# Edge counts with two nodes packed in one column, the first product in fp32, and one-hots made in another order

### What does this kernel compute?

```python
def gnn0(x, edge_index, weight, bias):
    support = x @ weight
    adj = zeros((n, n)).at[src, dst].set(1.0) + eye(n)
    d = rsqrt(adj.sum(axis=1, keepdims=True))
    return (d * adj * d.T) @ support + bias

def gnn1(x, src, dst, edge_weight, gamma, beta, cheb_W, cheb_b, lin_W, lin_b):
    xn = layernorm(x) * gamma + beta
    deg = segment_sum(edge_weight, src)
    dinv = where(deg > 0, rsqrt(deg), 0)
    norm_w = -dinv[src] * edge_weight * dinv[dst]
    prop = lambda h: segment_sum(norm_w[:, None] * h[src], dst)
    T0, T1 = xn, prop(xn)
    out = T0 @ cheb_W[0] + T1 @ cheb_W[1]
    for k in range(2, 5):
        T2 = 2 * prop(T1) - T0
        out += T2 @ cheb_W[k]
        T0, T1 = T1, T2
    return xn @ lin_W.T + lin_b + leaky_relu(out + cheb_b, 0.01)

# x is (256, 512), 4096 edges between 256 nodes, every weight matrix is 512 x 512
x = x + gnn0(relu(layernorm(x)), (src, dst), L0_W, L0_b)
x = x + gnn1(relu(layernorm(x)), src, dst, edge_weight, ...)
```

### Which lines change?

The 256 destination nodes of the count are packed into 128 columns: node n and node n + 128 share a column, with the value 255/256 for the first and 4096 for the second. One matmul of a chunk then replaces two, and the packed one-hots are built by a compare over 128 numbers and a multiply by the value. Both halves of the adjacency are taken back out of one sum by four VectorE instructions in place of two. The plain destination one-hots, which the weighted sum still needs, are made apart and mostly later. The first product `x @ W0` is done with unsplit fp32 operands, so W0 and its input are no longer split. The low halves of chunks 4 to 11 of `wdst_r` are made by GpSimd, one instruction per chunk; ScalarE and VectorE had them. The places of `weighted` in TensorE's list move: two chunks go between the halves of the aggregation, and chunks 12 and 13 from behind the transposes to behind the first products with the first Chebyshev matrix. That matrix's low-half products wait for each half of it apart. The spread of `dinv` is two fp32r matmuls in place of one fp32 matmul. The order of some loads changes too.

```diff
-LOW_BY_ACT = [0, 1, 2, 3, 8, 9, 10, 11, 12, 13]
+LOW_BY_ACT = [0, 1, 2, 3, 12, 13]
+LOW_BY_POOL = [4, 5, 6, 7, 8, 9, 10, 11]
+LOW_BY_DVE = [c for c in range(EC) if c not in LOW_BY_ACT + LOW_BY_POOL]
+HIGH_NODE = 4096.0
+LOW_NODE = 255.0 / 256.0
...
-WARM_MATMULS = 12
+WARM_MATMULS = (15, 2)
...
@@ sync @@
+            for g in range(2):
+                sp.wait_ge(srcs[g], 16)
             for s in range(1, NW):
-                if s >= RAW:
-                    sp.wait_ge(wlo_made, PIECE * (s - RAW + 1))
+                if s == RAW:
+                    sp.wait_ge(sup_done, NH)
+                elif s > RAW:
+                    sp.wait_ge(wlo_made, PIECE * (s - RAW))
...
@@ gpsimd @@
             src_group(1)
+            cast_high(1)
...
-            cast_high(1)
+            pool.wait_ge(ew_ready, 1)
+            for c in LOW_BY_POOL:
+                pool.wait_ge(dst_ones, c + 1)
+                nc.gpsimd.tensor_tensor(wdst_r[:, c, 1], dst1[:, c], ew_lo[:, c:c + 1].broadcast_to([P, N]),
+                                        ALU.mult).then_inc(wdst_lo_pool, 1)
             src_group(2)
...
@@ scalar @@
-            high_of_w0(0)
             for i in range(2):
                 act.wait_ge(turned, NH)
-                nc.scalar.activation(t_hi[:, 2 * i:2 * i + 2], t_ps[i][:].rearrange("p (c n) -> p c n", c=2),
-                                     ACT.Copy).then_inc(thi_made, 1)
-            high_of_w0(1)
+                nc.scalar.activation(t32[:, 2 * i:2 * i + 2], t_ps[i][:].rearrange("p (c n) -> p c n", c=2),
+                                     ACT.Copy).then_inc(t0_made, 1)
...
-            high_of_w0(1)
...
             wdst(0, range(4))
-            wdst(1, range(2))
+            wdst(1, range(4))
             act.wait_ge(deg_done, 1)
             nc.scalar.activation(deg0[:], deg_ps[:, 0:2 * NH].rearrange("p (h t) -> p h t", t=2)[:, :, 0],
                                  ACT.Copy).then_inc(deg_copied, 1)
-            wdst(1, range(2, 4))
-            wdst(0, range(4, 8))
+            wdst(0, range(4, 7))
             for h in range(NH):
                 act.wait_ge(sscale_made, 1)
                 act.wait_ge(sup_done, h + 1)
                 nc.scalar.activation(sup_hi[:, h], sup_ps[h][:], ACT.Copy,
                                      scale=sup_scale[:, h:h + 1]).then_inc(suphi_made, 1)
-            for c in (8, 9):
-                wdst(0, range(c, c + 1))
-                wdst(1, range(c, c + 1))
-            wdst(0, range(10, 11))
+            wdst(0, range(7, 10))
...
+            wdst(0, range(10, 12))
+            for c in (12, 13):
+                wdst(0, range(c, c + 1))
                 wdst(1, range(c, c + 1))
-                wdst(0, range(c, c + 1))
+            wdst(0, range(14, 15))
...
@@ vector @@
+            nc.vector.tensor_scalar(ed_high[:], ed[:, 1], float(P), None, ALU.is_ge).then_inc(high_made, 1)
+            def compare(rows_out, ends):
+                width = rows_out.shape[2]
+                pairs = [P, rows_out.shape[1], width // 2, 2]
+                nodes = iota[:, 0:width].rearrange("p (m t) -> p m t", t=2).unsqueeze(1).broadcast_to(pairs)
                 return nc.vector.tensor_tensor(rows_out.rearrange("p r (m t) -> p r m t", t=2), nodes,
                                                ends.unsqueeze(2).broadcast_to(pairs), ALU.is_equal)
 
-            def onehot_chunk(c):
-                onehot_rows(onehot[:, c // QUAD, :, c % QUAD], ed[:, c // QUAD, :, c % QUAD]).then_inc(onehots, 1)
-            def onehot_quad(g):
-                onehot_rows(onehot[:, g].rearrange("p s c n -> p (s c) n"),
-                            ed[:, g].rearrange("p s c t -> p (s c) t")).then_inc(onehots, QUAD)
+            def src_onehot(first, count):
+                chunks = slice(first, first + count)
+                compare(src1[:, chunks], ed[:, 0, chunks]).then_inc(src_ones, count)
+            def dst_onehot(first, count):
+                chunks = slice(first, first + count)
+                compare(dst1[:, chunks], ed[:, 1, chunks]).then_inc(dst_ones, count)
+            def packed_onehot(first, count):
+                chunks = slice(first, first + count)
+                dve.wait_ge(mod_made, 1)
+                compare(packed[:, chunks], ed_mod[:, chunks]).then_inc(packed_ones, count)
+            def packed_value(first, count):
+                chunks = slice(first, first + count)
+                pairs = [P, count, P // 2, 2]
+                dve.wait_ge(value_made, 1)
+                dve.wait_ge(packed_ones, first + count)
+                rows = packed[:, chunks].rearrange("p r (m t) -> p r m t", t=2)
+                nc.vector.tensor_tensor(rows, rows, ed_value[:, chunks].unsqueeze(2).broadcast_to(pairs),
+                                        ALU.mult).then_inc(packed_made, count)
...
-            for c in range(2 * QUAD):
-                onehot_chunk(c)
+            src_onehot(0, 4)
+            dve.wait_ge(high_made, 1)
+            nc.vector.scalar_tensor_tensor(out=ed_mod[:], in0=ed_high[:], scalar=-float(P), in1=ed[:, 1],
+                                           op0=ALU.mult, op1=ALU.add).then_inc(mod_made, 1)
+            nc.vector.tensor_scalar(ed_value[:], ed_high[:], HIGH_NODE - LOW_NODE, LOW_NODE,
+                                    ALU.mult, ALU.add).then_inc(value_made, 1)
+            packed_onehot(0, 4)
+            packed_value(0, 4)
+            packed_onehot(4, 4)
+            src_onehot(4, 4)
+            packed_value(4, 4)
 
             dve.wait_ge(in_ew, 16)
             nc.vector.tensor_copy(ew_hi[:], ew[:]).then_inc(ew_hi_made, 1)
-            onehot_quad(2)
+            packed_onehot(8, 8)
+            src_onehot(8, 8)
+            packed_value(8, 8)
             dve.wait_ge(ew_hi_made, 1)
             nc.vector.tensor_tensor(ew_lo[:], ew[:], ew_hi[:].bitcast(F32), ALU.subtract).then_inc(ew_ready, 1)
-            for g in range(3, EC // QUAD):
-                onehot_quad(g)
+            dst_onehot(0, 4)
+            packed_onehot(16, 8)
+            src_onehot(16, 8)
+            packed_value(16, 8)
+            packed_onehot(24, 8)
+            src_onehot(24, 8)
+            packed_value(24, 4)
+            packed_value(28, 4)
             dve.wait_ge(sq_made, NH)
             nc.vector.tensor_scalar(ve[:, 0], x_sq[:], 1.0 / D, EPS, ALU.mult, ALU.add).then_inc(ve_made, 1)
-            t_low(0)
+            dve.wait_ge(eye_made, 1)
+            dve.wait_ge(counted, 1)
+            nc.vector.tensor_scalar(high_counts, count_ps[:, 0:N], 1.0 / HIGH_NODE, None,
+                                    ALU.mult).then_inc(high_counts_made, 1)
+            nc.vector.scalar_tensor_tensor(out=adj[:, 1], in0=count_ps[:, 0:N], scalar=HIGH_NODE - 8.0,
+                                           in1=eye[:, 0:N], op0=ALU.is_ge, op1=ALU.add).then_inc(adj_made, 1)
+            dve.wait_ge(high_counts_made, 1)
+            nc.vector.scalar_tensor_tensor(out=low_nodes, in0=high_counts, scalar=HIGH_NODE, in1=count_ps[:, 0:N],
+                                           op0=ALU.mult, op1=ALU.not_equal).then_inc(low_nodes_made, 1)
+            dve.wait_ge(low_nodes_made, 1)
+            nc.vector.tensor_tensor(adj[:, 0], low_nodes, eye[:, P:P + N], ALU.add).then_inc(adj_made, 1)
+            dst_onehot(4, 4)
             add_bias(0)
-            dve.wait_ge(eye_made, 1)
-            for q in range(NH):
-                dve.wait_ge(counted, 1)
-                nc.vector.scalar_tensor_tensor(out=adj[:, q], in0=count_ps[q][:, 0:N], scalar=1.0,
-                                               in1=eye[:, P - q * P:P - q * P + N], op0=ALU.min,
-                                               op1=ALU.add).then_inc(adj_made, 1)
-            t_low(1)
-            low(0, 0)
-            low(0, 1)
+            dst_onehot(8, 4)
             dve.wait_ge(rs_made, 1)
             dve.wait_ge(dn_made, 1)
             nc.vector.tensor_tensor(sup_scale[:], dn[:], rs[:, 0], ALU.mult).then_inc(sscale_made, 1)
-            wdst_low(4, 4)
+            dst_onehot(12, 4)
             for h in range(NH):
...
             low(1, 1)
+            dst_onehot(16, 8)
             low(2, 0)
             low(2, 1)
+            dst_onehot(24, 8)
             wdst_low(16, 4)
...
-                nc.vector.tensor_scalar(diag[:, h], eye[:, P:2 * P], dinv[:, h:h + 1], None,
+                nc.vector.tensor_scalar(diag_hi[:, h], eye[:, P:2 * P], dinv[:, h:h + 1], None,
                                         ALU.mult).then_inc(diag_made, 1)
+            for h in range(NH):
+                dve.wait_ge(diag_made, h + 1)
+                nc.vector.scalar_tensor_tensor(out=diag_lo[:, h], in0=eye[:, P:2 * P], scalar=dinv[:, h:h + 1],
+                                               in1=diag_hi[:, h].bitcast(F32), op0=ALU.mult,
+                                               op1=ALU.subtract).then_inc(diag_made, 1)
...
@@ tensor @@
-            def count_chunk(c, first, last):
```

(166 more changed lines are left out.)

22 lines of the change are left out of this document (3 added, 19 removed).

### Where does the old version spend its time?

How to read it: one execution, slowest core, us unless ns; L and a number is a source line. 1 busy time by engine, 2 the same in 40 slices (tenths; PEclk the granted TensorE clock), 3 DMA queues, 4 the chain that set the end, 5 groups by cost and what they waited for, 6 DMA issues and landing times.

```text
span 85.1 us, 1181 instructions
## 1 busy us (share of the span) xinstructions
PE 81.4 (96%) x398; PEld 65.5 (77%) x398; DVE 65.3 (77%) x112; ACT 48.2 (57%) x92; POOL 9.7 (11%) x20
## 2 busy tenths in 40 slices
PE   5999999999999999999999999999999999999970
PEld 3779877874887776888888888888888888888960
DVE  3799998997995899999898053690487499796670
ACT  6097899678799799899900190650454220220400
POOL 6100613540026202000000030000000000000000
PEclk9999999999999999999999999999999999999999
DMA  0785379999999943799402750003920000000033
GB/s 15 257 269 221 81 185 389 400 402 384 375 404 413 402 154 108 233 398 322 178 0 23 264 206 0 0 0 43 368 82 8 0 0 0 0 0 0 0 123 123
DMA packets 6805, 14.54 MB, mean 171 GB/s; under 512 B 784, under 2 KB 1040, under 8 KB 6800
## 3 DMA queue, kind: packets, MB, share of 16 engines
q1 hardware_dynamic: 5152, 9.23, 34.2%
q0 software_dynamic: 1648, 5.24, 18.0%
HBM read 9.75 MB, written 0.52 MB: 121 GB/s over the span
## 4 chain that ended last, share of the span: by engine, by line
PE 88%; DVE 7%; issue 1%; DVEq 0%
PE bank L702 36%; PE bank L743 15%; PE bank L818 13%; PE bank L654 10%; PE bank L806 3%; PE bank L666 3%; PE bank L757 3%; DVE w_lo L439 3%; PE bank L727 2%; PE bank L672 2%; DVE t_hi L523 1%; DVE t L523 1%; DVE t_lo L533 1%; DVE wdst_r L426 1%; PE bank L718 1%
## 5 line engine op out<-in xcount | busy, mean ns | idle before, releaser
L439 DVE TENSOR_TENSOR w_lo<-raw,w_hi 128x1024 fp32r<-128x1024 f32 x14 | 16.4, 1219 | 0.0
L743 PE MATMUL bank<-wdst_r,src_r 128*128 128x512 f32 x64 | 15.3, 392 | 0.0
L301 ACT ACTIVATE wdst_r<-onehot,ew_hi 128x256 fp32r<-128x256 bf16 x32 | 13.9, 500 | 0.0
L743 PEld LDWEIGHTS bank<-wdst_r,src_r 128*128 128x128 f32 x64 | 11.9, 188 | 2.5
L702 PE MATMUL bank<-w_hi,t_hi 128*128 128x512 f32 x52 | 13.5, 397 | 0.0
L702 PE MATMUL bank<-w_hi,t_lo 128*128 128x512 f32 x52 | 13.1, 393 | 0.0
L702 PE MATMUL bank<-w_lo,t_hi 128*128 128x512 f32 x44 | 11.4, 398 | 0.1
L702 PEld LDWEIGHTS bank<-w_hi,t_lo 128*128 128x128 f32 x52 | 9.7, 188 | 2.1
L702 PEld LDWEIGHTS bank<-w_hi,t_hi 128*128 128x128 f32 x52 | 9.5, 188 | 2.2 <-issue 0.3
L293 ACT ACTIVATE w_hi<-raw 128x1024 fp32r<-128x1024 f32 x10 | 10.0, 1054 | 0.9 <-DMA raw<-wt 0.9
L702 PEld LDWEIGHTS bank<-w_lo,t_hi 128*128 128x128 f32 x44 | 8.2, 188 | 2.2 <-DVE w_lo L439 0.5
(11 more groups left out here) (110 smaller groups left out, 107.8 us busy)
## 6 DMA issues: line engine op xcount, KB each, us to landing
raw<-wt SPq DMA_DIRECT2D x6, 1024.0 KB, 5.7
src_r<-onehot POOLq DMA_DIRECT2D x2, 1024.0 KB, 10.5
src_r<-onehot POOLq DMA_DIRECT2D x4, 512.0 KB, 4.4
raw<-w SPq DMA_DIRECT2D x2, 512.0 KB, 5.3
w_hi<-wt POOLq DMA_DIRECT2D x1, 1024.0 KB, 8.8
x_sb<-x SPq DMA_DIRECT2D x2, 256.0 KB, 3.1
row_bias<-rows SPq DMA_DIRECT2D x1, 512.0 KB, 10.0
row_bias<-rows SPq DMA_DIRECT2D x1, 256.0 KB, 2.6
```

The costliest lines, as they stand in the source:

```text
L301: nc.scalar.activation(wdst_r[:, c, part], onehot[:, c // QUAD, 1, c % QUAD], ACT.Copy, scale=scale[:, c:c + 1]).then_inc(made, 1)
L439: nc.vector.tensor_tensor(w_lo[slot][:, part], raw[:, s % RAW, part], w_hi[slot][:, part].bitcast(F32), ALU.subtract).then_inc(wlo_made, 1)
L743: mm = nc.tensor.matmul(aw_ps[m][:], src_r[:, c % SRC_RING, m * P:(m + 1) * P], wdst_r[:, c].rearrange("p t n -> p (t n)"), start=c == 0, ...
```

### How long did it take before?

| | |
|---|---|
| median of 3 runs | 87.48 us (87.01 to 87.89) |
| the profiled execution | 86.93 us, span 85.1 us |
| PE busy | 81.4 us (96%) |
| DVE busy | 65.3 us (77%) |
| ACT busy | 48.2 us (57%) |
| POOL busy | 9.7 us (11%) |
| granted TensorE clock | 1.00 |

### What did the forecast say?

TensorE sets the end, through when the first Chebyshev product is done, near 36 us. Terms of +0.4 and +0.6 us were summed as about +0.9 us, giving 88.4 us, range 86.4 to 89.8; slower by over 1%: 0.43.

### Did it help?

Run time went up by 1.8%.

The kernel takes 88.73 us (88.70 to 88.82) against 87.25 us for the kernel before (86.98 to 87.89): a ratio of 1.0179, with a 95% interval of 1.0135 to 1.0223. The change makes it slower by about 1.5 us. The four runs of the kernel before spread over 0.9 us here; in 14 later runs it took 86.97 us, and against that the change costs 1.8 us, close to the growth of the span. The span of the profiled execution went from 85.1 to 87.0 us at a granted clock of 0.999; PE's busy time fell from 81.4 to 79.4 us, and VectorE's rose from 65.3 to 67.5 us.

A forecast was written before the change was run, and what follows sets the result against it.

The forecast's parts named there:

- The chunks between the halves of the aggregation: TensorE, aggregation: two weighted chunks take 0.9 us there; x1 starts near 22.2 us instead of 21.79, +0.4 us.
- The scaled half of the support: Before the aggregation: the degree chain frees the scaling near 18.7 us, so the first scaled half still starts at about 18.75 us.
- The chunks behind the first Chebyshev products: TensorE, between first and second products: four chunks instead of two, +0.9 us against about 0.3 us of slack, +0.6 us.
- The counts: TensorE loses 32 of 64 matmuls, but VectorE paces them: last packed chunk near 14.1 us, counts near 14.6 us.
- The fp32 products: TensorE, W0: eight of 0.86 us, 6.9 us against 5.5 us, paid by the counts' saving; both halves end near 18.7 us.
- The splitting of W0: Rival: its removal (3.8 us of VectorE) brings x1 forward, kernel ends at 86.2 us; faster by over 1%: 0.25.
- The shorter spread of `dinv`: Spread of dinv: worth 0.2 us, which its extra VectorE steps take back.
- GpSimd's eight low halves: GpSimd: its eight multiplies should fit before the second reciprocal root.

### Why was the prediction right, and which term of it was too small?

The prediction was that the kernel gets slower by about 0.9 us, to 88.4 us, since the work saved on the tensor engine lies where VectorE sets the pace, while two moved pairs of weighted chunks (two matmuls a chunk, of the 32 chunks that make up the weighted adjacency) land on the chain of work that sets the end. Measured were 88.73 us against 87.25 us, 1.5 us slower (ratio 1.0179, 1.0135 to 1.0223). The direction and the main mechanism were right and the size too small. That the time itself came within 0.3 us has luck in it: the forecast started from 87.48 us, the median of three runs, and 14 later runs of the same kernel gave 86.97 us, against which the loss is 1.8 us. Its two terms, 0.4 and 0.6 us, also add up to 1.0 and not to the 0.9 us that it used.

**The main cause is the place of four weighted chunks.** Chunks 0 and 1 went between the halves of the aggregation, and chunks 12 and 13 from behind the transposes to behind the first Chebyshev products. With both moves undone and everything else of the change kept, the kernel took 86.95 us against 86.97 us for the kernel before (ratio 0.9992, 0.9967 to 1.0017). With the two moves alone in the old kernel it took 88.34 us, plus 1.36 us. Undoing one move alone gave 87.75 us (chunks 0 and 1) and 87.78 us (chunks 12 and 13), each 1.0 us of span. By the chain the rest, up to 0.4 us, comes from the product of the first layer (the support), whose scaled half started 0.45 us later; since with the moves undone it was still late and the kernel level, it costs time only while the moves stand.

**The chunks between the halves of the aggregation: right in kind, too small.** The prediction had 0.9 us of matmuls there but let only 0.4 us reach `x1`, the first layer's output; it names no saving for the rest, only that both halves of the support would end 0.9 us earlier. That saved nothing: in one piece the aggregation took 2.35 us in the changed kernel and 2.34 us in the kernel before. With the chunks it took 1.43 + 0.91 + 0.92 = 3.26 us, so all of the 0.9 us reached `x1`.

**The scaled half of the support: it was to start at 18.75 us as before, and started at 19.20 us.** The prediction had the degrees free the scale near 18.7 us, and VectorE's multiply for it did start at 18.68 us, but by two errors that cancel: the adjacency was done at 16.82 us and not at the forecast 16.2 us, and the steps from there to the multiply took 1.86 us and not the 2.5 us that were left for them. The multiply itself then cost 0.33 us more than before, which is contention the prediction did not have. The 128x2 multiply took 0.49 us while GpSimd's first low half ran beside it, and 0.16 us when GpSimd was made to wait for it; the kernel then took 88.38 us, 0.35 us less. The 0.9 us in the aggregation and the 0.45 us here are the 1.36 us by which `x1` came late, where the prediction had 0.4 us.

**The chunks behind the first Chebyshev products: right in kind, and close in size.** Predicted were 0.6 us (0.9 us less some slack). The start of the first matrix's low-half products moved by 2.15 us, 1.36 us of it from `x1`, so 0.8 us; some 0.3 us came back behind them, where the 32 matmuls from there to chunk 16 took 7.27 us instead of 7.55 us. That leaves 0.5 us; moving the two chunks back in the changed kernel gave 1.0 us, since the 0.3 us came back there as well. The tensor engine did idle 0.8 us behind the transposes, as forecast, and the same two chunks cost nothing when they stood there.

**The counts: right that their saving is lost, wrong in what paces their end.** Forecast were packed one-hots done near 14.1 us, and counts at 14.6 us, 0.5 us behind them, because VectorE sets the pace. The one-hots were done at 14.01 us, against 12.59 us for the old ones: compare and multiply of 4096 numbers each is the same count of numbers as the 8192 compared before, and the multiply took as long as the compare (0.42 us for 512 numbers). The Trainium skill's page "VectorE: DVE Perf Modes", section "The perf-mode tier table", has one row for tensor_tensor and puts it in bf16 on SBUF at 1224 ns for 2048 numbers. The trace agrees for the compare, with 1.22 us; for 1024 numbers compare and multiply both took 0.68 us. But the counts ended only at 15.18 us, as their last group stood behind four fp32 products of 0.86 to 0.89 us in the tensor engine's list. With the multiplies left out, VectorE was done 2.2 us earlier, yet the scaled half gained only 1.0 us, all of it ahead of the third group of counts (chunks 8 to 15). VectorE also waited 0.56 us for the edge weights in that profile, so 1.0 us may understate the gain: the median was 87.41 us, 1.3 us less than the changed kernel.

**The fp32 products: right in size, too early in place.** 0.86 us for 512 columns was worked out from the 0.43 us of a 256-column one, and 0.86 to 0.89 us was measured. The last of the eight ended at 19.30 us (17.34 + 1.96) and not near 18.7 us, as they stand between and behind the counts and the degrees. The splitting of W0 on VectorE is gone, some 3.8 us, and new one-hot work took its place: VectorE's busy time rose by 2.2 us. The shorter spread of `dinv` took 0.28 us instead of 0.43 us, near the forecast gain of 0.2 us. GpSimd's eight low halves were done at 24.1 us, well ahead of the second reciprocal root at 27.2 us, as forecast.

So the halved counts gave the tensor engine nothing that it could use: its busy time fell by 2.0 us and it waited 3.8 us that it had not waited before.

### What carries over to other kernels?

Filler work for a waiting engine belongs where the trace shows that it waits, and not in the middle of a serial piece that others wait for: in front of an operand that came late it was free here, one place further on it cost its full length of 0.9 us. Here less work on the busiest engine was worth nothing, as the chain that feeds it got no shorter, so cost a change in the order of the chain and not in busy time. A tiny instruction of VectorE on the chain deserves a look at what GpSimd runs beside it, and the other way round.

### What did the runs show of the hardware?

VectorE and GpSimd held each other up, both ways. VectorE's 128x2 multiply, with both inputs in SBUF, stretched from 0.16 to 0.49 us and ended with GpSimd's multiply (19.17 and 19.15 us). Then VectorE's next compare came first (19.09 to 19.77 us, its usual 0.68 us), and GpSimd's second multiply took 1.12 us instead of 0.61 us, ending at 20.24 us. Its fifth (from 21.34 us), beside VectorE's add of the bias (21.25 to 21.94 us, both inputs in SBUF), took 1.06 us. The Trainium skill's page "SBUF — State Buffer", section "Who interferes with whom", says that only the port pair that the two engines share causes contention, that it is an exclusive lock, and that a VectorE instruction with two SBUF inputs contends with a GpSimd instruction that reads SBUF. All three durations agree with that. The eight GpSimd multiplies of 256 numbers took 5.58 us in all.
